# Matrix A of an attention kernel transposed in 32x32 blocks by VectorE, with a DMA through DRAM that moves the blocks between partitions

### Which function is being tuned?

```python
# x: (32, 256, 256), cond: (32, 256)
u = gelu(cond @ W_proj + b_proj)
x = x + (u @ W_u)[:, None, :] + x @ W_e
X1e = broadcast(cond)                  # the same row for all 256 positions
X = concatenate([X1e, x], axis=-1)
Q1, K1 = X1e @ Wq1 + bq1, X1e @ Wk1 + bk1
Q2, K2 = x @ Wq2 + bq2, x @ Wk2 + bk2
V = X @ Wv + bv
A = softmax(Q2 @ K2.T / 16) - alpha * softmax(Q1 @ K1.T / 16)
out = x + A @ V
```

### Which lines change?

For the first 30 batches TensorE no longer transposes A. ScalarE's `normalise` writes A into `a_cut`, in an order in which 32 keys stand together; one VectorE instruction transposes every 32x32 block (`blocks`); one DMA stores the 128x512 result to DRAM, and four DMAs load it into `a_keys`, each with the 32 partitions of one block of keys, in pieces of 512 bytes. ScalarE makes the high part of A from `a_keys` in SBUF, and GpSimd the low part (before: VectorE, from PSUM). A v is issued two batches behind the scores (before: one), with a fourth buffer of `o_ps` in the bank that `at_ps` had. The orders of TensorE, ScalarE and VectorE in the loop are new: values come before the rows of x1, the high and low part of x1 come first in an iteration, and the high part of A last. SyncE's queue now carries the store and the loads of A beside the input and the output. The last two batches keep the transposes of TensorE.

```diff
     VN = D + 2
-    NX, NO, NP, NV = 4, 3, 3, 3
+    NX, NO, NP, NV = 4, 3, 4, 3
+    QB = P // 32
+    BY_DMA = B - 2
     with ExitStack() as ctx:
...
         r_den = sb("r_den", [P, ST])
-        a_nat = sb("a_nat", [P, ST, S])
+        a_dram = nc.dram_tensor("a_dram", (2, P, QB, DT * ST * 32), F32, kind="Internal").ap()
+        a_cut = sb("a_cut", [P, QB, DT, ST, 32])
+        a_blocks = sb("a_blocks", [P, 2, QB, DT * ST * 32])
+        a_keys = sb("a_keys", [P, 2, QB, DT, ST, 32])
+        a_nat = sb("a_nat", [P, 2, ST, S])
         a_h = sb("a_h", [P, 2, ST, S], F32R)
...
         s_ps = ps("s_ps", [P, ST, S])
-        at_ps = ps("at_ps", [P, ST, S])
         v_ps = ps("v_ps", [P, ST, 512])
...
         u_ps = pieces(s_ps[:])[0]
-        r_ps, q1_ps, k1_ps, c_ps = pieces(at_ps[:])[:4]
-        sums_ps = at_ps[:].rearrange("p t n -> p (t n)")[:, 8 * B:9 * B + 1]
+        r_ps, q1_ps, k1_ps, c_ps = pieces(o_ps[:, NP - 1])[:4]
+        sums_ps = o_ps[:, NP - 1].rearrange("p t n -> p (t n)")[:, 8 * B:9 * B + 1]
         h0_ps = pieces(s_ps[:])[1][:, :, 0:1]
-        last_ps = (at_ps[:, 0, :], t_ps[:, 0, :])
+        last_ps = (s_ps[:, 0, :], t_ps[:, 0, :])
+        def keys_of(i):
+            return a_keys[:, i % 2].rearrange("p b k s j -> p (k s) b j")
         def bias_of(name, t):
...
             load(3)
-            for j in range(B - 1):
-                if j + NX < B:
-                    load(j + NX)
-                sp.wait_ge(o_done, j + 1)
-                sp.dma_start(out[j], o_sb[:, j % NO]).then_inc(o_stored[j % NO], 16)
+            def store_blocks(i):
+                n = i % 2
+                sp.wait_ge(blocks_done, i + 1)
+                if i >= 2:
+                    sp.wait_ge(a_loaded[n], 16 * QB * (i // 2))
+                sp.dma_start(a_dram[n], a_blocks[:, n]).then_inc(a_stored[n], 16)
+            def load_keys(i):
+                n = i % 2
+                sp.wait_ge(a_stored[n], 16 * (i // 2 + 1))
+                if i >= 2:
+                    sp.wait_ge(al_done, i - 1)
+                for q in range(QB):
+                    dst = a_keys[32 * q:32 * q + 32, n].rearrange("p q k s j -> p q (k s j)")
+                    src = a_dram[n][:, q, :].rearrange("(b p) e -> p b e", b=QB)
+                    sp.dma_start(dst, src).then_inc(a_loaded[n], 16)
+            def store_out(i):
+                sp.wait_ge(o_done, i + 1)
+                sp.dma_start(out[i], o_sb[:, i % NO]).then_inc(o_stored[i % NO], 16)
+            for i in range(B - 2):
+                if i >= 1:
+                    load_keys(i - 1)
+                if i + NX < B:
+                    load(i + NX)
+                if i >= 2:
+                    store_out(i - 2)
+                store_blocks(i)
+            load_keys(BY_DMA - 1)
+            for i in range(B - 4, B - 1):
+                store_out(i)
             for t in range(DT):
...
             pool.wait_ge(zeros_made, 1)
+            def a_low(i):
+                pool.wait_ge(ah_done, i + 1)
+                nc.gpsimd.tensor_tensor(a_l[:, i % 2].rearrange("p k (s b j) -> p (k s) b j", s=ST, b=QB), keys_of(i),
+                                        a_h[:, i % 2].bitcast(F32).rearrange("p k (s b j) -> p (k s) b j", s=ST, b=QB),
+                                        ALU.subtract).then_inc(al_done, 1)
             for j in range(B):
...
                     nc.gpsimd.memset(wv_l[:, :, D:VN].bitcast(F32), 0.0).then_inc(pad_made, 1)
+                if j >= 4:
+                    a_low(j - 4)
+            for i in range(B - 4, BY_DMA):
+                a_low(i)
         @block.tensor
...
                 pe.wait_ge(th_done, i + 1)
+                if i >= 1:
+                    pe.wait_ge(e_done, i)
                 for s in range(ST):
...
             def transposes(i):
-                pe.wait_ge(al_done, i)
-                pe.wait_ge(a_done, i + 1)
+                pe.wait_ge(a_done, 1)
                 for k in range(ST):
                     for s in range(ST):
-                        last = nc.tensor.transpose(at_ps[:, k, s * P:(s + 1) * P], a_nat[:, s, k * P:(k + 1) * P], ident[:])
+                        last = nc.tensor.transpose(t_ps[:, k, s * P:(s + 1) * P], a_nat[:, 0, s, k * P:(k + 1) * P], ident[:])
                 last.then_inc(at_done, 1)
             def last_transposes(i):
+                pe.wait_ge(al2_done, 1)
                 for s in range(ST):
-                    pe.wait_ge((a_done, a2_done)[s], (i + 1, 1)[s])
+                    pe.wait_ge((a_done, a2_done)[s], (2, 1)[s])
                     for k in range(ST):
-                        last = nc.tensor.transpose(last_ps[k][:, s * P:(s + 1) * P], a_nat[:, s, k * P:(k + 1) * P], ident[:])
+                        last = nc.tensor.transpose(last_ps[k][:, s * P:(s + 1) * P], a_nat[:, 1, s, k * P:(k + 1) * P], ident[:])
                 last.then_inc(at_done, 1)
...
                                   + [(v_l[:, m, k, c0], a_h[:, n, k, :]) for k in range(ST)], start=False)
-                pe.wait_ge(al_done, i + 1)
+                if i < BY_DMA:
+                    pe.wait_ge(al_done, i + 1)
+                else:
+                    pe.wait_ge(al2_done, i - BY_DMA + 1)
                 for t in range(DT):
...
             last.then_inc(prep_pe["sums"], 1)
-            scores(0)
-            pe.wait_ge(x1l_done, 2)
-            queries(1)
-            pe.wait_ge(xs_done, 3)
-            rows_of_x1(2)
-            pe.wait_ge(vl_done, 1)
-            values(1)
-            transposes(0)
-            for i in range(1, B - 2):
+            for i in range(B - 2):
                 scores(i)
-                mix(i - 1)
+                if i >= 2:
+                    mix(i - 2)
                 pe.wait_ge(x1l_done, i + 2)
                 queries(i + 1)
+                pe.wait_ge(vl_done, i + 1)
+                pe.wait_ge(bias_done, i + 1)
+                values(i + 1)
                 pe.wait_ge(xs_done, i + 3)
-                pe.wait_ge(o_done, i)
+                if i == 1:
+                    pe.wait_ge(prep_sb["sums"], 1)
+                if i >= 2:
+                    pe.wait_ge(o_done, i - 1)
                 rows_of_x1(i + 2)
-                pe.wait_ge(vl_done, i + 1)
-                values(i + 1)
-                transposes(i)
             scores(B - 2)
             pe.wait_ge(x1l_done, B)
             queries(B - 1)
+            mix(B - 4)
             pe.wait_ge(vl_done, B - 1)
             pe.wait_ge(bias_done, B - 1)
             values(B - 1)
-            pe.wait_ge(e_done, B - 1)
             scores(B - 1)
...
             def a_high(i):
-                act.wait_ge(at_done, i + 1)
-                copy(a_h[:, i % 2], at_ps[:]).then_inc(ah_done, 1)
+                act.wait_ge(a_loaded[i % 2], 16 * QB * (i // 2 + 1))
+                copy(a_h[:, i % 2].rearrange("p k (s b j) -> p (k s) b j", s=ST, b=QB), keys_of(i)).then_inc(ah_done, 1)
             def exponent(i):
...
                 act.wait_ge(rden_done, i + 1)
+                if i >= 1:
+                    act.wait_ge(blocks_done, i)
                 for s in range(ST):
-                    last = activation(a_nat[:, s, :], e_nat[:, s, :], ACT.Identity, bias=neg_alpha_p1[:, i:i + 1],
-                                      scale=r_den[:, s:s + 1])
-                last.then_inc(a_done, 1)
+                    last = activation(a_cut[:, :, :, s, :].rearrange("p q k j -> p k q j"),
+                                      e_nat[:, s, :].rearrange("p (k q j) -> p k q j", k=DT, q=QB), ACT.Identity,
+                                      bias=neg_alpha_p1[:, i:i + 1], scale=r_den[:, s:s + 1])
+                last.then_inc(cut_done, 1)
             act.wait_ge(prep_sb["r"], 1)
...
             activation(a1_exp[:], a1_diff[:], ACT.Exp).then_inc(prep_sb["a1_exp"], 1)
-            exponent(0)
-            t_high(1)
-            act.wait_ge(prep_sb["p1_columns"], 1)
-            normalise(0)
-            x1_high(2)
-            for i in range(1, B - 1):
-                a_high(i - 1)
-                v_high(i)
+            for i in range(B - 2):
+                if i >= 1:
+                    x1_high(i + 1)
                 exponent(i)
+                if i == 0:
+                    act.wait_ge(prep_sb["p1_columns"], 1)
+                normalise(i)
                 t_high(i + 1)
-                normalise(i)
-                if i + 2 < B:
-                    x1_high(i + 2)
+                v_high(i + 1)
+                if i >= 1:
+                    a_high(i - 1)
+            x1_high(B - 1)
+            exponent(B - 2)
+            t_high(B - 1)
+            act.wait_ge(rden_done, B - 1)
+            for s in range(ST):
+                last = activation(a_nat[:, 0, s, :], e_nat[:, s, :], ACT.Identity, bias=neg_alpha_p1[:, B - 2:B - 1],
+                                  scale=r_den[:, s:s + 1])
+            last.then_inc(a_done, 1)
+            a_high(B - 3)
             v_high(B - 1)
```

(63 more changed lines are left out.)

### What does the profiler show before the change?

The page is one execution under the profiler, slowest core; times in us unless marked ns, Lnnn a source line. Parts: engine busy times, 40 slices in busy tenths (PEclk is TensorE's granted clock), DMA queues, the critical chain, the costliest instruction groups (busy, mean ns, idle before and its releaser), DMA issues.

```text
span 265.5 us, 5408 instructions
## 1 busy us (share of the span) xinstructions
PE 258.3 (97%) x2123; PEld 255.9 (96%) x2123; DVE 166.3 (63%) x383; ACT 153.8 (58%) x395; POOL 84.5 (32%) x74
## 2 busy tenths in 40 slices
PE   6999999999999999999999999999999999999993
PEld 5999999999999999999999999999999999999992
DVE  0556766666767666667676666666766666667664
ACT  3343666656555666665556666665565666655570
POOL 2950334142333324043333332233333322330000
PEclk9999999999999999999999999999999999999999
DMA  7800022222211222222112222221022222210103
GB/s 234 325 2 0 0 84 79 81 79 78 80 42 43 79 81 79 83 80 77 48 39 79 81 79 79 81 77 52 33 83 79 79 81 81 79 40 4 38 2 120
DMA packets 11114, 19.53 MB, mean 74 GB/s; under 512 B 1617, under 2 KB 1873, under 8 KB 11089
## 3 DMA queue, kind: packets, MB, share of 16 engines
q1 hardware_dynamic: 10800, 19.14, 21.7%
q10 hardware_dynamic: 288, 0.04, 0.1%
HBM read 10.79 MB, written 8.39 MB: 72 GB/s over the span
## 4 chain that ended last, share of the span: by engine, by line
PE 92%; DVE 3%; ACT 2%; DMA 1%; issue 0%; DVEq 0%
PE o_ps L215 33%; PE v_ps L215 17%; PE s_ps L215 16%; PE t_ps L215 16%; PE at_ps L278 5%; PE at_ps L209 2%; DMA condT<-in_cond_columns 1%; PE s_ps L209 1%; ACT e_nat L431 1%; PE v_ps L329 1%; DVE neg_max L509 1%; DVE v_l L501 1%; PE v_ps L291 1%; DVE o_sb L528 0%; ACT a_nat L438 0%
## 5 line engine op out<-in xcount | busy, mean ns | idle before, releaser
L195 POOL TENSOR_TENSOR x_h<-x_col,zeros 128x512 fp32r<-128x512 f32 x32 | 41.7, 1303 | 147.7 <-DMA x_col<-in_x_columns 138.3
L431 ACT ACTIVATE e_nat<-s_ps,exp_bias 128x256 f32<-128x256 f32 x64 | 29.8, 471 | 52.8 <-DVE exp_bias L518 52.8
L495 DVE SCALAR_TENSOR_TENSOR t_l<-t_ps,h0T,t_h 128x256 fp32r<-128x256 f32 x64 | 28.0, 479 | 28.4 <-ACT t_h L417 28.3
L488 DVE SCALAR_TENSOR_TENSOR x_l<-o_ps,rT,x_h 128x256 fp32r<-128x256 f32 x64 | 28.1, 480 | 27.7 <-ACT x_h L411 27.7
L197 POOL TENSOR_TENSOR x_l<-x_col,x_h 128x512 fp32r<-128x512 f32 x32 | 41.5, 1296 | 2.5
L417 ACT ACTIVATE t_h<-t_ps,h0T 128x256 fp32r<-128x256 f32 x64 | 26.9, 472 | 16.0 <-PE t_ps L215 16.0
L438 ACT ACTIVATE a_nat<-e_nat,neg_alpha_p,r_den 128x256 f32<-128x256 f32 x62 | 33.7, 596 | 0.0
L426 ACT CAST a_h<-at_ps 128x512 fp32r<-128x512 f32 x31 | 18.2, 587 | 23.3 <-PE at_ps L278 23.3
L505 DVE TENSOR_TENSOR a_l<-at_ps,a_h 128x512 fp32r<-128x512 f32 x31 | 21.4, 692 | 13.8 <-ACT a_h L426 13.8
L411 ACT ACTIVATE x_h<-o_ps,rT 128x256 fp32r<-128x256 f32 x64 | 26.6, 470 | 4.1 <-PE o_ps L215 4.1
L215 PE MATMUL s_ps<-x_h,t_h 128*128 128x256 f32 x128 | 28.3, 303 | 0.1
(11 more groups left out here) (98 smaller groups left out, 544.8 us busy)
## 6 DMA issues: line engine op xcount, KB each, us to landing
x_col<-in_x_columns SPq DMA_DIRECT2D x32, 256.0 KB, 2.8
out<-o_sb SPq DMA_DIRECT2D x31, 256.0 KB, 2.0
wv_in<-in_wv_rows SPq DMA_DIRECT2D x2, 256.0 KB, 5.6
wk2T_in<-in_wk_columns SPq DMA_DIRECT2D x1, 257.0 KB, 4.8
wp_in<-in_wp_rows SPq DMA_DIRECT2D x1, 256.0 KB, 2.8
wu_in<-in_wu_rows SPq DMA_DIRECT2D x1, 256.0 KB, 3.2
we_in<-in_we_rows SPq DMA_DIRECT2D x1, 256.0 KB, 4.6
wq2T_in<-in_wq_columns SPq DMA_DIRECT2D x1, 256.0 KB, 5.0
```

Of the source, the lines that this page charges most:

```text
L195: nc.gpsimd.tensor_tensor(x_h[:, j % 2], x_col[:, j % NX], zeros[:], ALU.add).then_inc(xh_done, 1)
L431: last = activation(e_nat[:, s, :], s_ps[:, s, :], ACT.Exp, bias=exp_bias[:, s:s + 1], accum_out=den[:, s:s + 1])
L488: last = stt(out=x1_l[:, i % 2, t, :], in0=o_ps[:, i % NP, t, :], scalar=rT[:, t, i:i + 1], in1=x1_h[:, i % 2, t, :].bitcast(F32), op0=ALU ...
L495: last = stt(out=t_l[:, i % 2, e, :], in0=t_ps[:, e, :], scalar=h0T[:, e:e + 1], in1=t_h[:, i % 2, e, :].bitcast(F32), op0=ALU.add, op1=AL ...
```

### What were the times without the change?

| what | value |
|---|---|
| time, median of 3 runs (lowest to highest) | 266.99 us (266.92 to 268.29) |
| time of the profiled execution | 267.42 us |
| its span | 265.5 us |
| busy, share of the span: PE, DVE, ACT, POOL | 97%, 63%, 58%, 32% |
| TensorE clock granted over the span | 0.999 |
| DMA: moved, mean rate | 19.53 MB, 74 GB/s |
| `a_nat<-e_nat` on ACT (L438), from SBUF, 128x256 | x62, mean 596 ns |
| `t_h<-t_ps` on ACT (L417), from PSUM, 128x256 | x64, mean 472 ns |
| `a_h<-at_ps` on ACT (L426), from PSUM, 128x512 | x31, mean 587 ns |
| `a_l<-at_ps` on DVE (L505), 128x512 | x31, mean 692 ns |
| `x_h`, `x_l` of the input on POOL (L195, L197), 128x512 | x32 each, mean 1303 and 1296 ns |

### What was predicted before the run?

TensorE, busy for 97% of the span, was taken as the bound: 13 us less gives 254 us, then 3 us lost to the loop and 1 us for the first batches; predicted 257.5 us, range 253 to 267.

### Did it help?

Faster: a run takes 5.0% less time than it did.

The kernel takes 254.04 us (median of 4 runs, 253.47 to 255.16) against 267.27 us before in the same comparison. The ratio is 0.9504, with a 95% interval of 0.9458 to 0.955. The change makes the kernel 13.2 us faster.

A forecast was written before the change was run, and what follows sets the result against it.

The forecast's parts named there:

- The term for TensorE: Four transposes of A per batch leave TensorE's chain: 30 x 0.435 us = 13 us gained, down to 254 us.
- the 4 us held back from the gain: Loss set against the full gain: 0.1 us per batch, 3 us, plus 1 us for the first batches.
- a loop between ScalarE and VectorE: Closed by the new order, from one high part of x1 to the next: estimated at 7.1 to 7.3 us.
- The low part of x1: Step of the ScalarE and VectorE loop after the high part of x1, counted at 0.88 us before the maximum.
- the 2.8 us: Loop steps of two normalisations and the high parts of t, v and A: about 2.8 us by their means.
- The 1 us for the first batches: Start of the kernel: 1 us counted as lost because the first batches run without A v.
- The round trip of A: Store and loads through DRAM, blocks to keys: about 7 us, where a delay of two batches leaves about 7.5.
- the feared case: Round trip of 8.5 us: ScalarE waits for keys every batch, kernel ends at 270 us; chance of slower 0.16.
- The low part of A on GpSimd: The low part of A, 0.69 us on VectorE, goes to GpSimd, which was said to have room.

### Why was the prediction right?

**The main cause.** The kernel was 13.2 us faster because TensorE, which sets the period, no longer spends 0.435 us per batch on transposing A. Thirty batches times 0.435 us are 13.05 us. The steady period went from 7.57 to 7.14 us. Two runs show that it is this time, to within about 1 us: with four idle transposes per batch put back into the new kernel it took 266.64 us, the old time (ratio 0.9985, interval 0.9966 to 1.0005, period 7.57 us); with three of the four transposes left out of the old kernel, in the old order, it took 257.54 us (period 7.25 us), where three quarters of 0.435 us in 29 batches give 257.8 us.

**What was predicted.** The forecast was 257.5 us, from 253 to 267; measured were 254.04 us. The term for TensorE, 13 us, and the period of 7.14 us without the transposes were right.

**The step that was mis-sized: the 4 us held back from the gain.** The prediction counted 0.1 us per batch, 3 us in all, as lost, because in the new order a loop between ScalarE and VectorE closes (high part of x1, low part, maximum, bias, exponent, normalisation, high parts of t, v and A, next x1), and it put this loop at 7.1 to 7.3 us. The loop is there, but it takes 6.91 us: that is the period when four more matmuls per batch were taken off TensorE, and the kernel then stopped at 248.60 us instead of about 239 us, an estimate of TensorE's work alone. So the loop stands 0.23 us behind TensorE and takes nothing from the gain.

Two terms of the loop's sum were too long. The low part of x1, put at its duration of 0.88 us, is followed by the maximum 0.79 us after its start in the new kernel (121.01 to 121.80). The two normalisations and the high parts of t, v and A were put at 2.8 us; in the run that the loop bounds they take 2.69 us from start to start (121.87 to 124.56 in its timeline).

That the 2.8 us came so near is luck. It was said to be the sum of their means, but the high part of t is two instructions, as the normalisation is, and by the means of the old trace the sum is 2 x 596 + 2 x 472 + 590 + 587 ns = 3.31 us; 2.8 us comes out when one of the two is left out. What was also left out is that each operation of ScalarE starts some 0.1 us before the last one ends, six times in this stretch, and the two faults nearly cancel. With all durations counted, the same sum would have been about 7.65 us, more than the old period of 7.57 us, and would have forecast no gain at all. A loop is to be added up from start to start, not from durations.

**The 1 us for the first batches.** TensorE does wait 0.6 us for the low part of x1 in the first 40 us of the new kernel, and once more 0.4 us near the end. Two waits that the old kernel had, 0.2 us at the start for the low part of v and 0.4 us at the end for the bias, are gone. That leaves 0.4 us, less than the spread of the new kernel's runs (253.47 to 255.16 us). In the two profiled executions it is also hidden by a chance start: the values of the first batch begin 0.83 us earlier in the new kernel (19.52 against 20.35 us). The change is not the reason, as they begin at 20.39 us in the new kernel with the idle transposes and at 19.58 us in the old kernel with one transpose of four. The difference lies in the twenty matmuls after 9 us, which take from 3.7 to 5.1 us in the profiled executions at hand; why they vary stays open.

**The round trip of A.** It was put at 7 us, and the feared case at 8.5 us, with ScalarE waiting for the keys and 270 us. From the trace of the new kernel it is about 5.9 us, an estimate: the store lands 2.0 us after its issue, the four loads are issued within 2.35 us, and each lands 2.0 us after its own issue. In the new kernel nothing waits for it, with some 1.5 us spare. How much later it could be, and what a delay of one batch would cost, was not tried.

**The low part of A on GpSimd.** The prediction said that GpSimd has room, and that holds: 1.30 us per batch, and no wait of TensorE for it shows. The move matters more than was said. With the low part of A made by VectorE from the same operands in SBUF, the kernel took 263.74 us. VectorE's pass took 0.68 to 0.69 us in the three batches in which it met no pass of GpSimd. In the other 27 it ended 0.55 to 0.56 us after the end of the GpSimd pass that it met, and was stretched to 0.93 us in the median of all 30 and 1.63 us at worst. The Trainium skill, SBUF — State Buffer, section "SBUF: two separate sides", says that a VectorE operation with two inputs in SBUF and a GpSimd operation that reads SBUF exclude each other for the whole instruction; the trace agrees, with the same 0.55 us from one end to the other in 27 of 27 batches.

**A slower path that wins.** The Trainium skill, VectorE: DVE Perf Modes, section "Rules for kernel authors", names TensorE for a 128x128 transpose where PSUM can take it. Taken alone the trace agrees: four such pieces cost TensorE 0.435 us, the new way 0.71 us of VectorE and about 5.9 us of transfers, an estimate. But the 0.435 us stood on the chain and the others do not, and so the kernel gains all of them.

### What carries over to other kernels?

Where one engine sets the period, the worth of taking work off it is that work's time on that engine, read from the chain and not from the mean duration of an instruction, times the number of batches; a detour may take far longer, here about 5.9 us for 0.435 us, if its latency is covered by a later use. Before trusting the full gain, follow the new orders round as a loop, from start to start, and see how far the next bound lies: here 0.23 us per batch, so the next saving on TensorE of 0.47 us gave only half. A pass is not moved freely from one engine to another: here, with both operands in SBUF, VectorE's pass was held until the GpSimd pass that it met had ended, and 9.7 of the 13.2 us were lost.

### What did the runs show that was not expected?

A transpose of 128x128 in fp32 shows a duration of 272 ns, but in the stream of matmuls it takes 0.11 us of TensorE, as the old kernel with one transpose of four shows. With the low part of A on VectorE, its tensor_tensor with both operands in SBUF went from 0.68 to as much as 1.63 us beside GpSimd's passes, and these grew too, from a mean of 1296 ns to 1562 ns for the low part of the input. VectorE's tensor_tensor with one operand in PSUM, the low part of v, kept its time (0.68 us for the one that ran beside GpSimd at 126.43, and a mean of 680 ns). When TensorE was held back by another engine, the wait stood in the list of its weight loads (5.9 us) and hardly in that of its matmuls (0.8 us).
